# Bias products in eight pieces, and value projections around the last turnings of norm 2

## Chip, cores and metric

One Trainium2 chip. The program runs on eight cores, core c on row c of the batch (4096 tokens of 1024 features), with no exchange between them. The metric is the device time of the slowest core, in microseconds, as the median of several runs.

## The reference

Two pre-norm layers, each of attention and a feed-forward network, around a float32 residual stream. Cut to what matters here:

```python
x = x + sigmoid_attention(layernorm(x))      # layer 0: 16 heads, causal, signs on q, k, v
x = x + swiglu(layernorm(x))                 # int weights / 127, hidden 3072
# layer 1, attention, on n = layernorm(x):
q, k, v = split(n @ W_qkv + b_qkv)           # 1024 each
scores = (q @ k.T) / 512 * band_mask         # the last 256 positions, no softmax
x = x + layer_norm(scores @ v) * ln_w + ln_b
x = x + ternary_linear(quantise(layernorm(x)))
```

Since there is no softmax, q @ k.T is taken as n A n.T with A = Wq Wk.T (`product`). The biases add two vectors, Wk.T bq and Wq.T bk with their low-order parts (the two columns of `b2`), and one scalar bq . bk. These are the "products of A's factors with the biases".

## The kernel before

The tokens are worked through in eight blocks of 512. A block b goes through: attention of layer 0 (kinds `qk`, `av`, `oe`, `ot`), norm 1 (`a1`, `b1`, `t1`), gates and up projections (`g`, `u`, 24 each), down projections (`y`, 24), norm 2 (`a2`, `b2`, `t2`, one per tile of 128 tokens), the queries through A (`q`, 8) and one row for the bias (`r`), the value projections (`v`, 8), band scores (`s`), band sums (`o`) and the rest of layer 1. In a norm, `a` is the statistics (VectorE) and the reciprocal root (GpSimd), `b` the normalisation (VectorE, to `xnt`), `t` the turning of the tile on TensorE and VectorE's copy of it (for norm 2 into `kl`). A `v` with index i projects tile i % 4 onto half i // 4 of the features.

All engines walk one list of such items. `order()` makes it. Each stream of items is laid between two points of a common axis (block b's attention lies from b to b + 1), an item at its share of the stream's cost (`merged_at`); the first block's start is merged in this way alone. From block 1 on, `placed` deals the other items out between the visits of attention, by `tensor_time` of each, at a pace that makes them come out even. So the dense part of block b lies between the attention visits of block b + 1, and the preparation of block b + 2 (`pa`, `pb`, `pt`, `ks`: the normalisation, turning and storing of its keys and values) is mixed in.

The items that the change touches:

- At the start of the program, A's product is made in 16 units `pr` (8 matmuls of 512 columns each), mixed with block 0's last attention, norm 1 of block 0 and the preparation of block 1. After unit 15, `pc` makes all bias products in one go: 272 matmuls of two columns (`bias_products`), into one bank. VectorE then combines them in eight small operations (`cq`, `wtk`, `bb`), which the queries and the row of block 0 use.
- In `dense_items`, norm 2's tiles 0 and 1 are dealt with beside the down projections; tiles 2 and 3 follow the last of these, and then queries, row and values:

```python
    for kind, i in (("a2", 2), ("a2", 3), ("b2", 2), ("b2", 3), ("t2", 2), ("t2", 3)):
        out.append((1.4, (kind, b, i)))
    out += [(1.8, ("q", b, o)) for o in range(8)]
    out.append((1.8, ("r", b, 0)))
    out += [(1.8, ("v", b, i)) for i in range(8)]
```

The first query waits for all four copied tiles. ScalarE copies queries and the row out of their banks, VectorE the values (line 1337) and the band scores.

Banks: outside the last stages there are three (`F`) for everything but attention. `Plan` gives an item the bank that was used longest ago; one that must stay is listed in `held`, as the two of the down projections are for six units.

Weights: a ring of five slots (`WRING`). A load goes, in the order of first use, into the slot whose last user comes first, and is asked for when that user is done: by SyncE for bf16 copies in device memory (`wb`, `ad`), by GpSimd where int32 or float32 is converted on the way (gates, up and values in block 0, some of them in block 1). Each query load serves two units; two value loads together serve four, as each value unit reads both.

On GpSimd, after each normalisation of norm 2, the layer-norm bias of layer 1 is added to the tile of x (line 740).

Of the kernel before, what the change touches and what calls it, by code (L numbers as in the profile page):

```python
# [100 lines left out]
def dense_items(b):  # L101
    out = []
    for h in range(NH):
        out += [(1.8, ("g", b, h)), (1.8, ("u", b, h))]

    if b == LAST:
        return out
    beside = dict(enumerate((("a2", 0), ("a2", 1), ("b2", 0), ("b2", 1), ("t2", 0), ("t2", 1)), 14))
    for n in range(24):
        out.append((1.8, ("y", b, n)))  # L110
        if n in beside:
            kind, i = beside[n]
            out.append((0.2, (kind, b, i)))
    for kind, i in (("a2", 2), ("a2", 3), ("b2", 2), ("b2", 3), ("t2", 2), ("t2", 3)):
        out.append((1.4, (kind, b, i)))
    out += [(1.8, ("q", b, o)) for o in range(8)]
    out.append((1.8, ("r", b, 0)))
    out += [(1.8, ("v", b, i)) for i in range(8)]
    js = range(6) if b else range(2, 6)
    out += [(0.9, ("s", b, j)) for j in js]  # L120
    return out
# [71 lines left out]

def tensor_time(kind, b, i):

    if kind in ("a1", "b1", "t1") or kind in ("a2", "b2", "t2") and i > 1:
        return 1.0
    if kind == "s":
        return 9 * (BANDS if b < LAST else HALVES)[i][2] / 2300
    if kind in ("q", "r") and b == LAST:  # L200
        return 0.9
    if kind == "ot":
        return 0.5
    return {"pt": 0.5, "t1": 0.5, "t2": 0.5, "t3": 0.5, "pr": 1.8, "pc": 4.0, "g": 1.8, "u": 1.8,
            "y": 1.8, "q": 1.8, "r": 1.8, "v": 1.8, "o": 0.65, "z": 1.8}.get(kind, 0.0)


# [29 lines left out]

def order():
    spread = lambda items: [(1.0, i) for i in items]
    product = [(1.8, ("pr", 0, n)) for n in range(16)] + [(4.0, ("pc", 0, 0))]  # L240
    seq = prep_items(0)[:4] + [("fa", 0, 0)] + prep_items(0)[4:]
    seq += [("w0", 0, 0), ("rc", 0, 0)] + [("wx", 0, n) for n in range(6)]
    seq += merged((0.0, 1.0, attention_items(0)), (0.9, 1.7, product), (1.001, 1.5, norm_items("1", 0)),
                  (1.3, 1.75, spread(prep_items(1))))
    streams = [(1.03, 1.35, spread([("wx", 0, n) for n in range(6, 12)])),
               (1.12, 1.28, spread([("tu", 0, i) for i in range(2)])),
               (1.46, 1.54, spread([("tu", 0, i) for i in range(2, 4)]))]
    for b in range(NB):
        if b > 1:
            start = b - AHEAD[b - 1]  # L250
            streams.append((start - 0.45, start - 0.12, spread(prep_items(b))))
        if b:
            streams.append((b + 1 - LEAD + 0.002, b + 1.002, norm_items("1", b)))
        streams.append((b + 1, b + 2 if b < LAST else b + 1.57, dense_items(b)))
        streams.append((b + 2, b + (2.36 if b < LAST - 1 else 2.5), late_items(b) if b < LAST else spread(last_items())))
    rest = merged_at(*streams)
    for b in range(1, NB):
        lo, hi = 1.12 if b == 1 else b - AHEAD[b - 1], b + 1 - AHEAD[b]
        part = [item for at, item in rest if lo <= at < hi]
        seq += [item for at, item in rest if at < lo] if b == 1 else []  # L260
        seq += placed(part, attention_visits(b))
    return seq + [item for at, item in rest if at >= hi]
# [62 lines left out]
class Plan:  # L325


    def __init__(self):
# [11 lines left out]
        left, turns, held, n = [-1] * BANKS, [0] * BANKS, [], 0  # L340
# [11 lines left out]
        for item in base:  # L352
            kind, b, i = item
            if kind in HALF and kind != "hy":
                assert not held
                take((kind[1:], b, i))
            if kind in USES_BANK:
                if item not in self.use:
                    take(item)
                self.use[item].number = n  # L360
                n += 1
            if kind in ("y", "hy") and i % 6 == 0 and not held:
                held = [take(("y", b, i, 0))]
                held.append(take(("y", b, i, 1)))
            if kind == "hy" and i % 6 == 5:
                self.use["y", b, i - 5, 0].number, n = n, n + 1
            if kind == "y":
                if i % 6 == 5:
                    first, second = (self.use["y", b, i - 5, k] for k in (0, 1))
                    if first.number is None:  # L370
                        first.number, n = n, n + 1
                    second.number = n
                    for k in (0, 1):
                        left[held[k]] = place[item]
                    held = []
                self.slice[item] = n
                n += 1
            if item[0] in NORMS:
                self.job[item] = len(self.job)
            for one in loads_of(*item):  # L380
                self.load.setdefault(one, Load(one)).last = item
# [225 lines left out]
def wait_free(e, G, u):  # L607

    wait(e, G.fr[u.bank], u.turn)
# [238 lines left out]
def tensor_program(G, t):  # L848
    P = G.plan
# [97 lines left out]
                          stop=oc == 7)  # L947
        mm.then_inc(G.pf, 1)

    def bias_products(u):  # L950

        bq, bk = G.b2
        F = G.F[u.bank]
        for n in range(8):
            for oc in range(8):
                k0 = oc % 2 * 1024 + n * 128
                t.matmul(F[:, 2 * n:2 * n + 2], G.wk_at[oc // 2][:, k0:k0 + 128], bq[:, oc, :],
                         start=oc == 0, stop=oc == 7)
            for oc in range(8):
                w0 = (n % 2 * 8 + oc) * 128  # L960
                t.matmul(F[:, 16 + 2 * n:18 + 2 * n], G.wq_at[n // 2][:, w0:w0 + 128], bk[:, oc, :],
                         start=oc == 0, stop=oc == 7)
        for n in range(16):
            mm = t.matmul(F[0:1, 32:34], bq[:, n // 2, n % 2:n % 2 + 1], bk[:, n // 2, :],
                          start=n == 0, stop=n == 15)
        mm.then_inc(G.pf, 1)

    def scored(b, load, half, w0, u, part):

# [35 lines left out]
    for item in P.seq:  # L1005
# [6 lines left out]
        if kind == "qk":  # L1012
            scores(b, i)
        elif kind == "av":
            sums(b, i)
        elif kind == "y":
            if i < 6 and part[0] == 0:
                wait_freed(t, G, ("u", b, 4 * i + 3))
            down(b, i, part)
        if kind not in USES_BANK:  # L1020
            continue
        u, loads = P.use[kind, b, i], loads_of(kind, b, i)
# [28 lines left out]
            wait_free(t, G, u)  # L1051
            product(i, u)
        elif kind == "pc":
            t.wait_ge(G.b2d, 4)
            wait_free(t, G, u)
            bias_products(u)
        elif kind == "r":
            wait_free(t, G, u)
            row(b, i if b == LAST else None, u)
# [7 lines left out]
            scored(b, loads[0], i // 8 if b == LAST else None, 1024 * (i % 2), u, part)  # L1067
        elif kind == "v":
            if part[0] == 0:
                wait_free(t, G, u)  # L1070
            k0 = (4 * b + i % 4) % 6 * 128
            token_rows(lambda dc: G.kl[:, dc, k0:k0 + 128], loads, u, part)
# [338 lines left out]
```

## Time and profile before

| | us |
|---|---|
| runs, median of 3 | 2461.2 |
| lowest of the runs | 2456.4 |
| profiled execution | 2454.9 |
| its slowest core's span (core 5) | 2453.2 |
| spans of the eight cores | 2437.0 to 2453.2 |
| TensorE busy (92% of the span) | 2245.9 |
| ScalarE busy (51%) | 1240.3 |
| VectorE busy (50%) | 1225.5 |
| GpSimd busy (13%) | 313.6 |

The profile shows the slowest core of one execution. The mean granted clock of the cores is 0.970 to 0.975 of full speed. DMA engines are at 90% or more of their time in the first 245 us or so, and at 40 to 80% for most of the rest. Names in the rows: PE is TensorE, PEld its weight loads, DVE VectorE, ACT ScalarE, POOL GpSimd; L946 is line 946 of the kernel. A number in brackets behind a row is the idle time of the engine before it, and what ended it.

### The profile page before, as it was taken

What the parts mean: (1) busy time and instruction counts of PE and PEld (TensorE: products, weight loads), DVE (VectorE), ACT (ScalarE), POOL (GpSimd) and SP (SyncE); (2) the same over time, 40 slices, a digit from 0 to 9 for tenths busy, and PEclk for the clock granted to TensorE, in tenths of its full rate; (3) what the DMA queues carried; (4) which work ended last, traced back from release to release, by engine and by line L of the source; (5) the groups of instructions that cost most, each with busy time, mean ns of one, the idle gap of its engine ahead of it and who ended that gap; (6) DMA issues with size and microseconds to landing.
All of it is one profiled execution on the core that took longest, in us unless ns stands there. A gap on an engine that the chain in (4) does not pass through costs nothing.

```text
span 2453.2 us, 44823 instructions; the slowest of 8 cores (2437.0 to 2453.2 us)
## 1 busy us (share of the span) xinstructions
PE 2245.9 (92%) x13202; PEld 943.0 (38%) x13202; DVE 1225.5 (50%) x2302; ACT 1240.3 (51%) x1517; POOL 313.6 (13%) x327
## 2 busy tenths in 40 slices
PE   4779889998999999998999999999999999999976
PEld 2433343334443333333333344333333333344443
DVE  5444547533673537535475253652434631348355
ACT  3223235333554356555666656767668777641012
POOL 3110112101110201102010020110110100201022
PEclk9899989999999999999999999999999999999998
DMA  9999877784567743476335763346733356423664
GB/s 182 193 173 189 263 164 164 173 286 160 136 168 206 269 130 116 154 242 201 98 122 164 228 202 104 121 133 208 242 121 112 117 176 187 154 70 128 223 223 163
DMA packets 143633, 421.32 MB, mean 172 GB/s; under 512 B 15600, under 2 KB 27888, under 8 KB 143088
## 3 DMA queue, kind: packets, MB, share of 16 engines
q1 hardware_dynamic: 130272, 364.98, 46.4%
q0 software_dynamic: 13136, 53.48, 13.3%
q8 instruction: 124, 2.03, 0.3%
q14 instruction: 101, 0.83, 0.1%
HBM read 410.01 MB, written 58.72 MB: 191 GB/s over the span
## 4 chain that ended last, share of the span: by engine, by line
PE 75%; DVE 10%; DMA 7%; issue 6%; ACT 2%; POOL 0%; DVEq 0%; SPq 0%; ACTq 0%; POOLq 0%
PE F L901 20%; PE F L927 11%; PE S L862 10%; PE O L878 9%; PE F L911 8%; PE F L972 5%; DMA w<-wgu 3%; PE F L886 2%; PE S L901 2%; DMA wb<-w 2%; ACT at L783 1%; PE F L989 1%; DMA w<-wb 1%; PE F L998 1%; PE F L891 1%
## 5 line engine op out<-in xcount | busy, mean ns | idle before, releaser
L783 ACT ACTIVATE at<-S 128x1024 bf16<-128x1024 f32 (+3 forms) x1152 | 1034.3, 952 | 776.6 <-PE S L862 775.1
L901 PE MATMUL F<-fq,w 128*128 128x512 bf16 x2784 | 662.0, 382 | 24.3 <-DMA w<-wgu 18.0
L901 PEld LDWEIGHTS F<-fq,w 128*128 128x128 bf16 x2784 | 252.8, 98 | 385.0 <-issue 121.0
L927 PE MATMUL F<-w,h 128*128 128x512 bf16 x1440 | 342.0, 380 | 12.0 <-DMA w<-wb 9.0
L862 PE MATMUL S<-qh,kv 64*128 64x512 bf16 (+1 forms) x2240 | 332.4, 370 | 15.8 <-ACT at L783 10.1
L719 POOL TENSOR_TENSOR rs<-ve,half 128x1 f32<-128x1 f32 x160 | 105.3, 659 | 1643.8 <-DVE ve L1110 1636.2
L878 PE MATMUL O<-at,kv 128*64 128x512 bf16 (+1 forms) x2240 | 284.9, 374 | 10.4 <-DVE at L1237 8.2
L1327 DVE SCALAR_TENSOR_TENSOR sg<-F,sg 128x512 f32<-128x512 f32 x175 | 120.8, 690 | 274.9 <-ACT sg L814 273.9
L927 PEld LDWEIGHTS F<-w,h 128*128 128x128 bf16 x1440 | 129.4, 98 | 196.0 <-issue 62.6
L814 ACT ACTIVATE sg<-F 128x512 f32<-128x512 f32 x175 | 105.1, 601 | 159.9 <-PE F L901 152.3
L878 PEld LDWEIGHTS O<-at,kv 128*64 128x64 bf16 x2240 | 105.4, 110 | 179.7 <-issue 123.6
L862 PEld LDWEIGHTS S<-qh,kv 64*128 64x128 bf16 x2240 | 77.6, 94 | 246.2 <-issue 238.0
L1333 DVE TENSOR_TENSOR h<-sg,F 128x512 bf16<-128x512 f32 x173 | 118.6, 686 | 93.3 <-PE F L901 89.8
L1237 DVE TENSOR_TENSOR at<-at,tri 128x256 bf16<-128x256 bf16 x256 | 71.5, 291 | 129.6 <-ACT at L783 124.3
L972 PE MATMUL F<-kl,w 128*128 128x512 bf16 (+1 forms) x632 | 122.8, 347 | 14.3 <-DVE kl L1302 14.3
L911 PE MATMUL F<-w,fm 128*128 128x512 bf16 x472 | 117.7, 385 | 6.5 <-DVE fm L1302 3.2
L1337 DVE TENSOR_TENSOR vl<-F,c_bv 128x512 bf16<-128x512 f32 x59 | 40.7, 691 | 159.9 <-PE F L911 159.5
L1281 DVE SCALAR_TENSOR_TENSOR x<-F,x 128x512 f32<-128x512 f32 x60 | 41.2, 690 | 145.2 <-PE F L927 145.2
L911 PE MATMUL F<-w,kl 128*128 128x512 bf16 x472 | 112.9, 386 | 0.8 <-DMA w<-wb 0.8
L1105 DVE BATCH_NORM_STATS2 st<-x 128x6 f32<-128x512 f32 x132 | 90.8, 688 | 16.3 <-ACT x L842 11.7
L744 POOL TENSOR_TENSOR x<-x,c_bias 128x1024 f32<-128x1024 f32 x32 | 76.2, 2382 | 127.1 <-DVE h L1128 84.8
L1106 DVE BATCH_NORM_STATS2 st<-x 128x6 f32<-128x512 f32 x132 | 89.1, 675 | 0.0
(175 smaller groups left out, 1800.6 us busy)
## 6 DMA issues: line engine op xcount, KB each, us to landing
w<-wb SPq DMA_DIRECT2D x400, 512.0 KB, 4.5
kv<-kvd SPq DMA_DIRECT2D x280, 256.0 KB, 3.6
w<-wgu POOLq DMA_DIRECT2D x60, 512.0 KB, 9.5
w<-ad SPq DMA_DIRECT2D x36, 512.0 KB, 4.5
XOUT<-x SPq DMA_DIRECT2D x32, 512.0 KB, 5.3
x<-XIN SPq DMA_DIRECT2D x28, 512.0 KB, 7.3
wb<-w SPq DMA_DIRECT2D x28, 512.0 KB, 7.0
wb<-wd POOLq DMA_DIRECT2D x12, 512.0 KB, 42.6
```

Of the source, the lines that this page charges most:

```text
L719: e.tensor_tensor(out=G.rs[J % JOBS][:], in0=G.ve[J % JOBS][:], in1=G.half[:], op=ALU.pow).then_inc(G.lp, 1)
L783: a.activation(out=G.at[g % ATS][:, :, 0:n], in_=G.S[g % 2][:, :, 0:n], func=AF.Sigmoid, scale=0.5).then_inc(G.sa, 1)
L814: a.activation(out=G.sg[i % 2][:], in_=F[:], func=AF.Sigmoid, scale=1.0 / 127.0).then_inc(G.sd, 1)
L862: mm = t.matmul(G.S[g % 2][:, h, 0:512 - q0], keys[r, p % 4 * 128:p % 4 * 128 + 128], Q[r, q0:512], start=True, stop=True)
L878: mm = t.matmul(G.O[64 * h:64 * h + 64, q0:512], values[:, 64 * h:64 * h + 64], G.at[g % ATS][:, h, 0:512 - q0], start=p == 0, stop=p == 4 ...
L901: mm = t.matmul(G.F[u.bank][:], weights(load)[:, w0 + dc * 128:w0 + dc * 128 + 128], G.fq[:, dc, :], start=dc == 0, stop=dc == 7)
L911: mm = t.matmul(G.F[u.bank][:], tile(dc), weights(loads[dc // 4])[:, dc % 4 * 512:dc % 4 * 512 + 512], start=dc == 0, stop=dc == 7)
L927: mm = t.matmul(G.F[u.bank][:], G.h[:, h0:h0 + 128], weights(load)[:, j * 512:j * 512 + 512], start=n % 6 == 0 and j == 0, stop=n % 6 == 5 ...
L972: mm = t.matmul(G.F[u.bank][:, lo:hi], weights(load)[:, w0 + dc * 128:w0 + dc * 128 + 128], keys, start=dc == 0 and lo == 0, stop=dc == 7 ...
L1105: v.bn_stats(out=st[:, 0:6], in_=row[:, 0:512])
L1327: v.scalar_tensor_tensor(out=G.sg[i % 2][:], in0=F[:], scalar=1.0 / 127.0 / 127.0, in1=G.sg[i % 2][:], op0=ALU.mult, op1=ALU.mult).then_in ...
L1333: v.tensor_tensor(out=G.h[:, i * 512:(i + 1) * 512], in0=G.sg[i % 2][:], in1=F[:], op=ALU.mult).then_inc(freed, 1)
```

## The change

The bias products are cut into eight pieces, one per n of the loop, kinds `px` 0 to 6 and `pc`. One stands behind each of the product's units 8 to 15 in the product's stream; the last also makes the scalar. Their bank is taken at the first piece and held to the last. In the dense part, the norm steps of tiles 2 and 3 are followed by values 0 and 1, then the turnings of tiles 2 and 3, values 2 to 6, the queries, the row and value 7. Their weights in the merge and their prices in `tensor_time` become smaller. Each value unit now waits for the copied tile that it reads.

```diff
-    for kind, i in (("a2", 2), ("a2", 3), ("b2", 2), ("b2", 3), ("t2", 2), ("t2", 3)):
-        out.append((1.4, (kind, b, i)))
+    out += [(0.7, (kind, b, i)) for kind, i in (("a2", 2), ("a2", 3), ("b2", 2), ("b2", 3))]
+
+    out += [(1.8, ("v", b, i)) for i in range(2)]
+    out += [(0.7, ("t2", b, i)) for i in (2, 3)]
+    out += [(1.8, ("v", b, i)) for i in range(2, 7)]
     out += [(1.8, ("q", b, o)) for o in range(8)]
-    out.append((1.8, ("r", b, 0)))
-    out += [(1.8, ("v", b, i)) for i in range(8)]
+    out += [(1.8, ("r", b, 0)), (1.8, ("v", b, 7))]
...
-    if kind in ("a1", "b1", "t1") or kind in ("a2", "b2", "t2") and i > 1:
+    if kind in ("a1", "b1", "t1"):
         return 1.0
+    if kind in ("a2", "b2", "t2") and i > 1:
+        return 0.2
...
-    product = [(1.8, ("pr", 0, n)) for n in range(16)] + [(4.0, ("pc", 0, 0))]
+
+    product = [(1.8, ("pr", 0, n)) for n in range(8)]
+    for n in range(8):
+        product += [(1.8, ("pr", 0, 8 + n)), (0.5, ("px", 0, n) if n < 7 else ("pc", 0, 0))]
...
+            if kind == "px" and i == 0:
+                held = [take(("pc", 0, 0))]
+            if kind == "pc":
+                held = []
...
-    def bias_products(u):
+    def bias_products(n, u):
...
-        for n in range(8):
-            for oc in range(8):
-                k0 = oc % 2 * 1024 + n * 128
-                t.matmul(F[:, 2 * n:2 * n + 2], G.wk_at[oc // 2][:, k0:k0 + 128], bq[:, oc, :],
-                         start=oc == 0, stop=oc == 7)
...
+        for oc in range(8):
+            k0 = oc % 2 * 1024 + n * 128
+            t.matmul(F[:, 2 * n:2 * n + 2], G.wk_at[oc // 2][:, k0:k0 + 128], bq[:, oc, :],
+                     start=oc == 0, stop=oc == 7)
...
+        if n == 7:
+            for k in range(16):
+                mm = t.matmul(F[0:1, 32:34], bq[:, k // 2, k % 2:k % 2 + 1], bk[:, k // 2, :],
+                              start=k == 0, stop=k == 15)
+            mm.then_inc(G.pf, 1)
...
+        elif kind == "px":
+            if i == 0:
+                t.wait_ge(G.b2d, 4)
+                wait_free(t, G, P.use["pc", 0, 0])
+            bias_products(i, P.use["pc", 0, 0])
...
         elif kind == "v":
             if part[0] == 0:
+                wait_freed(t, G, ("t2", b, i % 4))
                 wait_free(t, G, u)
```

## Rows read from the trace of the kernel before

**Rows 1.** Page, part 4: the chain that ended last, by engine.
```profile
PE 75%; DVE 10%; DMA 7%; issue 6%; ACT 2%; POOL 0%; DVEq 0%; SPq 0%; ACTq 0%; POOLq 0%
```

**Rows 2.** Waits of PE: line, who ended them; us in total, times, longest.
```profile
PE F L886 <- DVE xnt L1116: 28.0, 11, 5.3
...
PE F L901 <- DMA w<-wgu: 18.0, 9, 4.5
```

**Rows 3.** Timeline of PE, 71 to 115 us: start, us, engine, line, operation.
```profile
71.96 8.80 PE L946 MATMUL F<-h,vl 128*128 128x512 bf16 x40
...
92.89 1.89 PE L946 MATMUL F<-h,kl 128*128 128x512 bf16 x8 [1.70 <-DVE fq L1302]
...
104.28 0.33 PE L961 MATMUL F<-b2k,vl 128*128 128x2 bf16 x7 [4.55 <-issue]
...
114.20 1.01 PE L886 MATMUL F<-idb,kl 128*128 128x128 bf16 x8 [5.59 <-issue]
```

**Rows 4.** Windows there: stretch, us; PE, PEld, DVE, ACT, POOL busy; PEclk, DMA, GB/s.
```profile
104.28:114.20 9.92, 4.33 (x128) 4.04 (x129) 2.14 (x10) 0.00 (x0) 0.96 (x1) 0.51 0.81 212
114.20:118.00 3.80, 3.80 (x16) 1.84 (x17) 0.69 (x1) 0.00 (x0) 0.91 (x1) 0.50 1.06 251
```

**Rows 5.** PE's instruction queue: page, part 3; then 101 to 102 and 111 to 112 us.
```profile
q8 instruction: 124, 2.03, 0.3%
...
q8 instruction: 1, 0.02, 7.5%
...
q8 instruction: 1, 0.02, 5.7%
```

**Rows 6.** Windows from the last down matmul to the first query, blocks 0 to 6.
```profile
298.61:311.31 12.70, 5.13 (x50) 3.21 (x49) 11.01 (x19) 2.81 (x4) 6.84 (x5) 0.78 0.83 213
569.35:580.69 11.34, 4.87 (x46) 3.44 (x45) 9.05 (x18) 1.94 (x2) 5.15 (x4) 0.77 0.54 182
848.20:860.25 12.05, 5.50 (x50) 3.35 (x49) 10.91 (x18) 3.88 (x4) 5.72 (x4) 0.80 0.51 175
1137.21:1149.04 11.83, 5.63 (x50) 3.78 (x50) 10.86 (x18) 4.00 (x5) 6.18 (x4) 0.71 0.43 139
1445.55:1457.38 11.83, 6.13 (x62) 3.15 (x61) 10.86 (x17) 5.83 (x7) 6.18 (x4) 0.95 0.68 196
1772.33:1785.00 12.67, 8.35 (x66) 4.05 (x65) 10.21 (x18) 7.55 (x8) 6.24 (x4) 0.87 0.71 209
2119.48:2131.63 12.15, 7.42 (x49) 2.85 (x49) 10.66 (x15) 7.55 (x8) 6.31 (x4) 0.86 0.39 121
sum 84.57, PE 43.01 PEld 23.82 DVE 73.55 ACT 33.56 POOL 42.62; mean PE 6.14 PEld 3.40 DVE 10.51 ACT 4.79 POOL 6.09
```

**Rows 7.** Windows of the 5 us behind them, first and last; PE busy, PEclk.
```profile
311.31:316.00 4.69, 4.69 (x20) 0.50 0.64 165
...
2131.63:2137.00 5.37, 5.37 (x25) 0.68 0.01 2
```

**Rows 8.** Timelines of DVE and PE at the end of norm 2, block 3.
```profile
1143.00 1.53 DVE L1116 TENSOR_SCALAR xnt<-x,mv,rs 128x1024 bf16<-128x1024 f32 x2
...
1146.81 0.68 DVE L1302 COPY kl<-F 128x1024 bf16<-128x1024 bf16 x1
...
1149.04 1.86 PE L972 MATMUL F<-kl,w 128*128 128x512 bf16 x4 [2.26 <-DVE kl L1302]
```

**Rows 9.** Timelines of DVE and POOL in block 0.
```profile
306.14 2.75 DVE L1116 TENSOR_SCALAR xnt<-x,mv,rs 128x1024 bf16<-128x1024 f32 x1 [0.51 <-POOL rs L719]
...
283.53 1.28 DVE L1281 SCALAR_TENSOR_TENSOR x<-F,x 128x512 f32<-128x512 f32 x2
...
283.99 2.36 POOL L740 TENSOR_TENSOR x<-x,c_lnb 128x1024 f32<-128x1024 f32 x1
```

**Rows 10.** Timeline of DVE, a value's evacuation; DMA issues, 270 to 350 us.
```profile
342.66 0.69 DVE L1337 TENSOR_TENSOR vl<-F,c_bv 128x512 bf16<-128x512 f32 x1 [1.03 <-PE F L911]
...
w<-wv POOLq DMA_DIRECT2D x4, 512.0 KB, 7.6
```

More of the change, by code:

```diff
@@ L203, in tensor_time @@
         return 0.5
-    return {"pt": 0.5, "t1": 0.5, "t2": 0.5, "t3": 0.5, "pr": 1.8, "pc": 4.0, "g": 1.8, "u": 1.8,
+    return {"pt": 0.5, "t1": 0.5, "t2": 0.5, "t3": 0.5, "pr": 1.8, "px": 0.5, "pc": 0.5, "g": 1.8, "u": 1.8,
             "y": 1.8, "q": 1.8, "r": 1.8, "v": 1.8, "o": 0.65, "z": 1.8}.get(kind, 0.0)
@@ L948, in product @@
         mm.then_inc(G.pf, 1)
-    def bias_products(u):
+    def bias_products(n, u):
         bq, bk = G.b2
         F = G.F[u.bank]
-        for n in range(8):
-            for oc in range(8):
-                k0 = oc % 2 * 1024 + n * 128
-                t.matmul(F[:, 2 * n:2 * n + 2], G.wk_at[oc // 2][:, k0:k0 + 128], bq[:, oc, :],
-                         start=oc == 0, stop=oc == 7)
[L959 to L966, printed above, removed]
+        for oc in range(8):
+            k0 = oc % 2 * 1024 + n * 128
+            t.matmul(F[:, 2 * n:2 * n + 2], G.wk_at[oc // 2][:, k0:k0 + 128], bq[:, oc, :],
+                     start=oc == 0, stop=oc == 7)
+        for oc in range(8):
+            w0 = (n % 2 * 8 + oc) * 128
+            t.matmul(F[:, 16 + 2 * n:18 + 2 * n], G.wq_at[n // 2][:, w0:w0 + 128], bk[:, oc, :],
+                     start=oc == 0, stop=oc == 7)
+        if n == 7:
[3 more added lines that the diff above has]
+            mm.then_inc(G.pf, 1)
     def scored(b, load, half, w0, u, part):
@@ L1053, in tensor_program @@
         elif kind == "pc":
-            t.wait_ge(G.b2d, 4)
-            wait_free(t, G, u)
-            bias_products(u)
+            bias_products(7, u)
         elif kind == "r":
```

## Prediction

> **What bounds the kernel now.** I read the chain that ended last first: three quarters of it are TensorE's own work, so an idle microsecond of TensorE that no other engine replaces is worth nearly a microsecond of the end [rows 1]. Then TensorE's waits: the two large ones that lie inside the kernel are for normalised rows of VectorE (xnt, 28.0 us in 11 waits) and for the gate and up weights (18.0 us in 9) [rows 2]. Then the timeline of the two places that the diff touches.
>
> Place one is the end of A's product in block 0. The bias products are very short, and TensorE stops twice: 4.55 us in the middle of them, 5.59 us behind them, both put down to "issue", that is to nothing that the profile shows [rows 3]. Between the stops it ran 128 matmuls and 129 weight loads, 257 instructions, in 4.33 us of work, 34 ns a pair [rows 4]. TensorE's instruction queue brought 124 packets of 2.03 MB, 16 KB each; one ran at 101, one at 111 us [rows 5], each some 3 us before TensorE went on (104.28, 114.20). So a stop is a wait for the next packet of some 256 instructions, which very small matmuls eat faster than it comes. Afterwards the granted clock is 0.50, the 1.2 GHz level, until 118 us [rows 4].
>
> Place two is the end of norm 2 in blocks 0 to 6: from the last down matmul to the first query matmul TensorE is busy for 43.01 of 84.57 us, so it idles 41.6 us, 4.3 to 7.6 a block; VectorE is busy for 73.55 of them [rows 6]. There VectorE bounds: residuals, two statistics, two normalisations, two copies of turned tiles, one behind the other. In block 3 the two normalisations begin at 1143.00, the first copy only at 1146.81, and the queries at 1149.04 [rows 8]. After the wait TensorE runs its next 5 us at a granted clock of 0.50 to 1.00 (seven stretches, 0.50 in the first, 0.68 in the last) [rows 7].
>
> **Part one: the bias products in eight pieces.** No matmul is added or removed (8 x 16 + 16). By the planner's rule (a stream's items are set at their share of its cost between its ends, and the product's total stays 32.8) the order behind unit 7 is: turn 0, unit 8, piece 0, unit 9, turn 1, piece 1, unit 10, piece 2, turn 2, unit 11, turn 3, piece 3, turn pt 0, unit 12, piece 4, unit 13, piece 5, pt 1, unit 14, piece 6, unit 15, pt 2, pt 3, piece 7. A unit takes 1.73 us (8.80 us less the last matmul's tail, for five) [rows 3], a piece of 16 some 0.5, a turning of eight 0.5 (1.01 at half the clock).
>
> The instructions: piece 0 to pt 0 hold about 256, one packet: four pieces, three units and four turnings, 2.0 + 5.2 + 2.0 = 9.2 us in place of the 4.33 of the burst; the packet behind it has four units, and lasts 10. From 104.28 to 114.20 is 9.92 us, the shortest distance between two packets' beginnings that the trace has. So of the second stop at most a microsecond remains. The first is open: when its packet was asked for cannot be read. Bound below: it comes at 101 whatever TensorE does. By my count TensorE is then through with the packet before at 94.7, waits until 104.3, runs the last four units partly at the low clock and reaches the gates at some 116 us, against 115 now (114.20 and a turning): no gain, up to 3 us of loss. Bound above: it is asked for as TensorE eats, so it comes early too, and 10.1 us of stops and some 2 of low clock go. I take the middle, 5 us at the gates.
>
> The Trainium skill (Runtime: NRT & Kernel Launch, Instruction fetch mechanics) says that instructions come in blocks of 256 and that the next is fetched while the current one runs, so that crossing is mostly hidden. The trace agrees on the size (257 between the stops) and not on "hidden" (4.55 and 5.59 us). By the rule the spread pieces would not stop at all, which is a rival below.
>
> The pieces' bank is held from piece 0 to piece 7, so the units and turns there share two banks instead of three. VectorE is the late one: turn 3 must wait for turn 2's copy, and the same engine already held unit 13 for 1.70 us at 92.89 [rows 3]. I put the extra at 1 us, within the bounds above. VectorE's eight small operations behind the pieces move behind the last key copies, and nobody waits for them before the queries.
>
> What of the 5 us lasts: behind the gates come the loads that convert weights, and TensorE waits 18.0 us for them [rows 2]. A start that is earlier does not make them shorter, so I keep about half, **3 us**, bounds -3 and +12.
>
> **Part two: two value projections ahead of the last turnings, five behind them.** Each is 8 matmuls of 512 columns, the unit of 1.73 us. The work is moved, not changed. v0 and v1 need only turned tiles 0 and 1, which are ready, so 3.46 us fall into the wait. Behind them v2 needs one copied tile, where the first query needs four: it may start a copy and a turning earlier, some 0.9 us. Against it stand VectorE's two evacuations of v0 and v1, 0.69 us each [rows 10], now ahead of the copies in its order, and turning 3, which needs v0's bank. Where VectorE is held up between normalisation and copy (block 3: 1144.5 to 1146.8 [rows 8]) they fit in; elsewhere they cost 1.4 less the 0.9. Over the seven blocks I count 0.3 won.
>
> The planner's prices: four norm steps fall from 1.0 to 0.2 and two turnings too, and 3.6 for v0 and v1 come in ahead of them, so from the last down unit to the last turning it counts 4.8 instead of 6.0. About 1.2 us less of attention lies there, of which I count 0.8 as lost cover, done later at no cost but no longer in the wait. A block: 3.46 + 0.3 - 0.8 = 3.0; times seven, **21 us**, half of the 41.6 us that idle. Bounds: no gain, if VectorE's chain grows by what TensorE does more; 41.6, if all of the wait goes.
>
> The low clock: the tails and the 5 us behind them together cost about 21 us of matmul time that full speed would not have: busy time x (1 - granted clock) gives 7.4 over the tails [rows 6] and 14 over the seven stretches behind (2.3 in the first, 1.7 in the last) [rows 7]. Two to four microseconds of idle will remain in blocks 0 to 4, so I take back 3 us; bounds 0 and 21.
>
> Costs. The weights of v0 now need to be there a query stage sooner: they load into the slots of the down units 19 and 20, so three units (5.2 us) and some attention lie between. A converted load of wv took 7.6 us [rows 10]; that is block 0 alone, 0 to 3 us, and I take 0. The same loads hold two slots until v7, behind the queries, leaving three for the four query loads: each serves two units (3.5 us of TensorE and the attention between), and the third and fourth are asked for five units ahead. Nothing, unless the queue is late. SyncE's and GpSimd's loads keep their order to TensorE's units. The band scores now have only v7 (1.73 us) between them and ScalarE's copies of the last query and of the row, where eight units lay: up to 0.5 us a block, I take 2 us. The wait added to each v (64 in all) is met when it is reached, except at v2.
>
> **Sum.** 3 + 21 + 3 - 2 = 25 us. The profiled execution took 2454.9 us, with a span of 2453.2; it becomes 2430. The median of the runs stands 6 us higher (2461.2, the lowest 2456.4), so I forecast **2436 us**, 1.0% less. Two per cent, about what a measurement here tells from no change, would be 49 us.
>
> **Rivals.**
> *It does little.* VectorE bounds the tail, and what is put into TensorE's wait only moves the wait: the evacuations and the copies behind them grow the chain, turning 3 waits for v0's bank, attention's masks queue behind. For it: 73.55 of 84.57 us of VectorE busy [rows 6]. Against it: TensorE's added 3.46 us need only 1.4 of VectorE. Then 7 us come from part two and 1 from part one: 2453 us.
> *More than I count.* Packets arrive in time and the shorter wait keeps the 2.4 GHz level: 12 us from part one, 21 + 13 from part two: 2415 us. For it: the spread packet lasts 9 to 10 us against 9.92. Against it: the loads behind the gates, and the idle that remains.
> *Slower: v0's and v1's evacuations stretched by GpSimd.* At this very place GpSimd adds the layer-norm bias to x, and VectorE's normalisation took 2.75 us beside it in block 0 [rows 9], 0.77 in block 3 (1.53 for two) [rows 8]. If the evacuations are stretched so, 2 us each, a block's 3.0 us become a loss of 1.0, 7 in all; with the 2 us before the band scores and nothing from part one that is 2470 us. It decides from 1.5 us of stretch for each evacuation. Against it: the residual update, also from a bank and float32 rows, took 1.28 us for two while GpSimd added [rows 9].
>
> The Trainium skill (SBUF — State Buffer, Who interferes with whom) has it that a VectorE operation with one SBUF input outside the two-port modes does not contend with GpSimd; the evacuation reads one input from PSUM. The trace agrees with the residual update's time, and I give the rival little.
>
> **Chances.** Forecast (2425 to 2447) 0.52; does little (2447 to 2461) 0.24; more (below 2425) 0.15; slower 0.09. The range from 2411 to 2464 takes in both ends of the middle cases and leaves out the deep end of "more" and most of "slower". Faster by over 2% (under 2412): 0.06, the deep end of "more". Slower by over 2% would need 2510 and is no case that I can build: 0.03. The rest, 0.91, lies within 2%.
>
> **What would show it.** Part one right: no "issue" stop of TensorE between 80 and 118 us, gates before 110 us; wrong: a stop of some 9 us near 95. Part two right: 16 to 22 us of idle left over the seven tails, L1337 of 0.69 us ahead of the last kl copies, and the value units where the waits on xnt stood; wrong: waits as long as before at turning 3 and at v2, or a wait for w at v0. The forecast fails most easily if stops that I take as independent are filled by the next wait: weights in blocks 0 to 2, or ScalarE's copies ahead of the band scores.

## Result and profile after

| | before | after |
|---|---|---|
| median of the runs beside each other, us | 2456.9 (14 runs) | 2476.2 (14 runs) |
| profiled execution, us | 2454.9 | 2463.8 |
| span of its slowest core, us | 2453.2 | 2462.1 |
| TensorE busy, us | 2245.9 | 2246.5 |

The ratio of the times is **1.0047 [1.0032, 1.0061]**: slower by half a per cent, some 12 us, where I had forecast 1.0% less. (The ratios here leave out executions in which some cores ran at a lower clock; the medians contain them.) The time lies above the range that I gave.

The chain that ended last, by engine, answers to [rows 1]: TensorE's share is two points lower, VectorE's and "issue" one higher each.

```profile
PE 73%; DVE 11%; DMA 7%; issue 7%; ACT 2%; POOL 1%; DVEq 0%; SPq 0%; ACTq 0%; POOLq 0%
```

**The end of A's product** [rows 3]. TensorE's timeline of the kernel after:

```profile
104.95 0.34 PE L971 MATMUL F<-b2k,kl 128*128 128x2 bf16 x8
105.22 0.32 PE L975 MATMUL F<-b2k,b2q 128*1 128x2 bf16 x7
106.56 0.36 PE L975 MATMUL F<-b2k,b2q 128*1 128x2 bf16 x9 [1.02 <-issue]
107.24 18.70 PE L912 MATMUL F<-fq,w 128*128 128x512 bf16 x80 [0.32 <-issue]
135.97 4.42 PE L912 MATMUL F<-fq,w 128*128 128x512 bf16 x10 [10.03 <-DMA w<-wgu]
```

The two stops of 4.55 and 5.59 us have become 1.02 and 0.32, and the gates begin at 107.24 instead of 115. Eighty matmuls later TensorE waits 10.03 us for a weight load.

Both profiles show the slowest core, and the cores differ. The stops between 80 and 118 us add up to 2.9 to 10.1 us on the eight cores before (median 5.7) and to 0.6 to 2.8 after (median 1.7); the core of [rows 3] has the longest. The gates begin at 106.1 to 115.0 us before (median 109.1) and at 106.1 to 112.0 after (median 107.7). So the pieces shorten the stops on the usual core too, but it gains less than the 7.8 us that the two timelines suggest.

**TensorE's waits** [rows 2]: line, who ended them; us in total, times, longest.

```profile
PE F L912 <- DMA w<-wgu: 27.2, 7, 10.0
...
PE F L897 <- DVE kst L1306: 17.8, 6, 4.9
PE F L922 <- DVE kl L1317: 15.7, 6, 3.7
...
PE F L912 <- DVE h L1348: 6.6, 8, 1.4
...
PE F L897 <- DVE xnt L1131: 3.6, 2, 1.9
```

The 28.0 us for normalised rows are down to 3.6. In their place the last turnings wait for the copy of a turned tile of the preparation (kst), and the gates for h, VectorE's product of gate and up (no such wait at the gates before). The wait for copied tiles (kl) is not new: value 2 has taken it over from the first query, where it was as long before:

```profile
PE F L972 <- DVE kl L1302: 14.3, 8, 3.5
```

**The tails.** Windows from the last down matmul to the first unit behind the last turning; columns as in [rows 4]:

```profile
307.20:317.60 10.40, 7.12 (x58) 3.55 (x56) 9.86 (x18) 2.86 (x4) 5.61 (x4) 1.00 1.02 198
...
1149.00:1164.50 15.50, 10.58 (x77) 5.06 (x76) 13.22 (x21) 4.38 (x7) 6.32 (x4) 0.78 0.57 200
...
sum 96.85, PE 59.03 PEld 28.51 DVE 88.83 ACT 31.73 POOL 43.32; mean PE 8.43 PEld 4.07 DVE 12.69 ACT 4.53 POOL 6.19
```

TensorE idles 37.8 us in them, 41.6 before [rows 6], although two value units now lie inside. VectorE is busy for 88.83 of 96.85 us. VectorE's timeline at the end of norm 2 of block 3 [rows 8]:

```profile
1155.85 3.85 DVE L1131 TENSOR_SCALAR xnt<-x,mv,rs 128x1024 bf16<-128x1024 f32 x2 [0.38 <-PE F L922]
1159.62 0.68 DVE L1306 COPY kst<-F 128x1024 bf16<-128x1024 bf16 x1
1160.22 0.67 DVE L1352 TENSOR_TENSOR vl<-F,c_bv 128x512 bf16<-128x512 f32 x1
1160.82 1.73 DVE L1252 TENSOR_TENSOR at<-at,tri 128x256 bf16<-128x256 bf16 x2
1162.47 0.68 DVE L1352 TENSOR_TENSOR vl<-F,c_bv 128x512 bf16<-128x512 f32 x1
1163.07 0.67 DVE L1317 COPY kl<-F 128x1024 bf16<-128x1024 bf16 x1
```

The turning of tile 2 waits here for the first of these copies (kst), which stands behind both normalisations in VectorE's order: the bank that it needs still holds a turned tile of the preparation.

**Stage by stage.** Which core is the slowest, and when its block 0 ends (299 to 317 us), varies from run to run. The later gate stages hardly vary where the order is the same: from block 3 on they agree to 0.15 us. The down stages vary more (345.1 and 338.7 us over five blocks in two runs of one kernel, e4 and e18). So I sum five whole blocks, from the last down matmul of block 1 to that of block 6, and cut each in four. Windows of the kernel before: the sum from the last down matmul to the first band score, then the last gate stage (first gate to first down matmul) and the sum of the five.

```profile
sum 319.98, PE 276.55 PEld 125.05 DVE 131.54 ACT 177.27 POOL 39.12; mean PE 55.31 PEld 25.01 DVE 26.31 ACT 35.45 POOL 7.82
...
1860.96:2044.54 183.58, 180.89 (x1050) 67.81 (x1049) 89.48 (x160) 139.94 (x166) 13.81 (x12) 1.00 0.44 138
sum 807.97, PE 801.57 PEld 306.98 DVE 443.19 ACT 539.94 POOL 74.95; mean PE 160.31 PEld 61.40 DVE 88.64 ACT 107.99 POOL 14.99
```

The same of the kernel after:

```profile
sum 309.57, PE 265.29 PEld 119.00 DVE 135.59 ACT 165.49 POOL 41.76; mean PE 53.06 PEld 23.80 DVE 27.12 ACT 33.10 POOL 8.35
...
1872.59:2058.97 186.38, 184.37 (x1081) 69.56 (x1082) 91.33 (x166) 144.37 (x172) 14.05 (x12) 1.00 0.44 138
sum 825.18, PE 813.13 PEld 310.89 DVE 449.41 ACT 552.92 POOL 75.93; mean PE 162.63 PEld 62.18 DVE 89.88 ACT 110.58 POOL 15.19
```

Up to the band scores the kernel after is 10.4 us shorter, 2.1 a block; in the gate stages, which the diff does not seem to touch, it is 17.2 longer. The lengths alone mislead, for attention has moved: TensorE's busy time falls by 11.3 us in the first stretch and rises by 11.6 in the gates. Its idle time goes from 43.4 to 44.3 us in the first and from 6.4 to 12.1 in the gates. So against the kernel before no idle time was saved on the way to the band scores, and the gates lost on top. This table is the measure of the experiments below (sums over five blocks, us; w is the merge weight of the norm steps, p their price in `tensor_time`):

| | w | p | down to band scores | to gates | gates | downs | all |
|---|---|---|---|---|---|---|---|
| before | 1.4 | 1.0 | 320.0 | 78.4 | 808.0 | 343.8 | 1550.1 |
| after | 0.7 | 0.2 | 309.6 | 77.5 | 825.2 | 342.3 | 1554.5 |
| e3, old order | 0.7 | 0.2 | 323.6 | 78.3 | 825.0 | 343.1 | 1569.9 |
| e18, values moved | 1.4 | 1.0 | 299.2 | 77.7 | 807.1 | 338.7 | 1522.7 |
| e9, values moved | 1.4 | 0.2 | 308.0 | 77.6 | 816.2 | 338.1 | 1539.9 |
| e14, values moved | 0.7 | 1.0 | 305.2 | 77.6 | 822.1 | 346.3 | 1551.1 |
| e15, as e14, sum kept | 0.7 | 1.0 | 307.9 | 77.7 | 808.3 | 340.8 | 1534.6 |
| e17, after, sum kept | 0.7 | 0.2 | 308.7 | 77.6 | 817.8 | 341.5 | 1545.5 |

The table does not hold the whole loss. The two spans differ by 8.9 us: the kernel after ends block 1 8.5 us later, the five blocks add 4.4, and the rest is 4.0 shorter. When block 1 ends differs more than that between the cores of one run (558.0 to 571.2 us before), so the first of these figures is not put down to the change here. As the median over the eight cores the five blocks add 7.6 us (1554.4 for 1546.8).

### The profile page after: what moved, and what is told of

The parts are those of the page before. It is cut to its first block, busy times and chain, and to the rows that moved or that the text cites. A ratio compares the mean times of both kernels' runs of the same rounds, so it can differ in the third digit from the quotient of the medians.

```text
span 2462.1 us, 44887 instructions; the slowest of 8 cores (2444.7 to 2462.1 us)
## 1 busy us (share of the span) xinstructions
PE 2246.5 (91%) x13202; PEld 939.1 (38%) x13202; DVE 1236.6 (50%) x2302; ACT 1242.0 (50%) x1517; POOL 320.9 (13%) x327
## 4 chain that ended last, share of the span: by engine, by line
PE 73%; DVE 11%; DMA 7%; issue 7%; ACT 2%; POOL 1%; DVEq 0%; SPq 0%; ACTq 0%; POOLq 0%
PE F L912 20%; PE F L938 11%; PE S L873 10%; PE O L889 9%; PE F L922 7%; PE F L983 4%; DMA w<-wgu 4%; PE F L897 2%; PE S L912 2%; DVE st L1120 2%; DMA w<-wb 1%; DVE st L1121 1%; PE F L1000 1%; PE F L1009 1%; PE F L902 1%
## 5 line engine op out<-in xcount | busy, mean ns | idle before, releaser
L938 PE MATMUL F<-w,h 128*128 128x512 bf16 x1440 | 343.2, 381 | 10.4 <-DMA w<-wb 6.2
L730 POOL TENSOR_TENSOR rs<-ve,half 128x1 f32<-128x1 f32 x160 | 112.6, 705 | 1659.9 <-DVE ve L1125 1659.9
L922 PE MATMUL F<-w,kl 128*128 128x512 bf16 x472 | 122.0, 404 | 17.4 <-DVE kl L1317 15.7
L1258 DVE TENSOR_SCALAR of<-O,c_bvv 128x512 f32<-128x512 f32 x64 | 47.9, 748 | 157.4 <-PE O L889 156.9
L983 PE MATMUL F<-kl,w 128*128 128x512 bf16 (+1 forms) x632 | 113.1, 332 | 6.7 <-DMA w<-ad 4.8
L1252 DVE TENSOR_TENSOR at<-at,tri 128x256 bf16<-128x256 bf16 x256 | 78.2, 321 | 73.3 <-ACT at L794 68.0
L1120 DVE BATCH_NORM_STATS2 st<-x 128x6 f32<-128x512 f32 x132 | 90.8, 688 | 16.1 <-ACT x L853 11.6
```

What stands on the lines that cost most here:

```text
L730: e.tensor_tensor(out=G.rs[J % JOBS][:], in0=G.ve[J % JOBS][:], in1=G.half[:], op=ALU.pow).then_inc(G.lp, 1)
L922: mm = t.matmul(G.F[u.bank][:], tile(dc), weights(loads[dc // 4])[:, dc % 4 * 512:dc % 4 * 512 + 512], start=dc == 0, stop=dc == 7)
L938: mm = t.matmul(G.F[u.bank][:], G.h[:, h0:h0 + 128], weights(load)[:, j * 512:j * 512 + 512], start=n % 6 == 0 and j == 0, stop=n % 6 == 5 ...
L983: mm = t.matmul(G.F[u.bank][:, lo:hi], weights(load)[:, w0 + dc * 128:w0 + dc * 128 + 128], keys, start=dc == 0 and lo == 0, stop=dc == 7 ...
L1120: v.bn_stats(out=st[:, 0:6], in_=row[:, 0:512])
```

## Experiments

My first theory after the result (R): the planner's lower numbers for the norm steps, not the moved work, make the loss. Rivals: VectorE's chain eats the gain of the moved values (V); the pieces disturb the start (P). All ratios are to the kernel before, with 95% intervals.

### Which part of the change

**e1_pieces**: the pieces alone; `dense_items`, the norm steps' prices and the wait of `v` as before.

> The bias products in pieces, the dense part as before. Theory V (the whole loss comes from norm 2's tail, where VectorE's chain grew; in block 0 the gain of some 8 us at the gates is only turned into waits for gate and up weights): ratio to before 0.999 to 1.001, the gates begin near 107 us, waits for w<-wgu in block 0 up by 7 to 10 us. Theory P (the loss comes from the pieces: the stores of A's product leave 5 us later and meet those of the keys and values, so block 1's attention begins 4 us later and block 0 ends later): ratio 1.002 to 1.005, block 1's first scores near 144 us, block 1's gates 4 to 5 us later than before. Theory R (prices): as V.

0.9992 [0.9961, 1.0022]. P called for 1.002 to 1.005, of which the interval just touches the edge; with e2 below, which loses without the pieces, it falls. In its trace the wait for gate weights has grown to 15.57 us: what the stops gave is waited for later. The longest such wait between 115 and 146 us is 4.3 to 18.0 us on its eight cores, and at most 3.4 in the kernel before.

```profile
142.35 5.13 PE L908 MATMUL F<-fq,w 128*128 128x512 bf16 x16 [15.57 <-DMA w<-wgu]
```

**e2_values**: the second part alone, with its new numbers; product and pieces as before.

> The value projections moved, with their waits and prices; the bias products in one go as before. Theory V: ratio 1.003 to 1.006; each tail's first copy into kl comes 2 to 4 us later after the last down unit than before, and the two value units that lie in front win nothing. Theory P: ratio 0.999 to 1.001. Theory R (the new prices deal attention out otherwise and lose it elsewhere): ratio 1.003 to 1.006, with the loss outside the tails.

1.0036 [1.0012, 1.0059]: this part makes the loss.

**e3_prices**: the order of before, only the numbers.

```diff
-        out.append((1.4, (kind, b, i)))
+        out.append((0.7, (kind, b, i)))
...
-    if kind in ("a1", "b1", "t1") or kind in ("a2", "b2", "t2") and i > 1:
+    if kind in ("a1", "b1", "t1"):
         return 1.0
+    if kind in ("a2", "b2", "t2") and i > 1:
+        return 0.2
```

> The new prices alone (0.7 in the merge, 0.2 per norm step in the dealing out), the order within the dense part as before. Theory R: ratio 1.003 to 1.005, most of the loss. Theories V and P: ratio 0.999 to 1.002, since VectorE's chain in the tail keeps its order.

1.0102 [1.0062, 1.0142]: the numbers alone cost one per cent, more than R gave them.

**e4_values_old_prices**: the values moved and their wait added; 1.4 and 1.0 kept.

```diff
+    out += [(1.4, (kind, b, i)) for kind, i in (("a2", 2), ("a2", 3), ("b2", 2), ("b2", 3))]
...
+    out += [(1.8, ("v", b, i)) for i in range(2)]
+    out += [(1.4, ("t2", b, i)) for i in (2, 3)]
+    out += [(1.8, ("v", b, i)) for i in range(2, 7)]
...
```

> The value projections moved, at the old prices (1.4 and 1.0). Theory R: ratio 0.993 to 0.999, the gain that was forecast comes out. Theory V: ratio 1.002 to 1.006 as with the new prices, since masks, evacuations and the bank still stand ahead of the copies. Theory P: 0.999 to 1.001.

0.9880 [0.9835, 0.9926]. R holds, with a larger gain than it said, and V falls: VectorE is as busy in the tails as in the kernel after, and the gain comes all the same. The seven tails, with 72 score matmuls in them before and 68 after, now hold 140, and TensorE idles 23.1 us:

```profile
sum 105.10, PE 82.00 PEld 37.55 DVE 90.75 ACT 53.48 POOL 43.40; mean PE 11.71 PEld 5.36 DVE 12.96 ACT 7.64 POOL 6.20
```

**e18_values_again**: the same kernel, later, beside e15 and e17.

> The kernel with the values moved at old weights and prices once more, for a narrower interval on the chip of its neighbours: 0.987 to 0.991 (0.988 before, between 0.9835 and 0.9926).

0.9885 [0.9862, 0.9908]. Its windows (down to band scores; last gate stage; gates):

```profile
sum 299.23, PE 263.50 PEld 120.82 DVE 135.65 ACT 177.81 POOL 41.16; mean PE 52.70 PEld 24.16 DVE 27.13 ACT 35.56 POOL 8.23
...
1844.68:2028.12 183.44, 178.63 (x1032) 67.88 (x1048) 89.46 (x160) 139.82 (x166) 13.82 (x12) 1.00 0.44 138
sum 807.14, PE 791.97 PEld 307.13 DVE 443.09 ACT 539.54 POOL 75.02; mean PE 158.39 PEld 61.43 DVE 88.62 ACT 107.91 POOL 15.00
```

The last gate stage is that of before to 0.14 us (183.58); in the kernel after it took 186.38. (Some matmul records are missing here and in e17, 1032 for 1048 weight loads in this stage, so TensorE's busy times of these two are not compared.)

**e8_after_old_prices**: the kernel after, with 1.4 and 1.0.

> The changed kernel with the planner's old weights (1.4 in the merge) and prices (1.0) for the norm steps and turnings, so: pieces, moved values, old prices. If the two parts add as they did one by one (pieces 0.9992, moved values at old prices 0.988): 0.987, some 2425 to 2445 us, with a wait of TensorE for gate and up weights near 136 us of some 10 us. If pieces and moved values disturb each other (the start of block 0 lies otherwise, other attention falls into the first tails): 0.993 or more.

0.9900 [0.9882, 0.9918]: both parts of the change with the old numbers are a gain of one per cent. Between this and the kernel after lie only the numbers: 1.5%, some 36 us.

### Which number, and where it costs

**e9_values_time_02**: as e4, price 0.2, merge weight 1.4.

> Values moved, merge weight of the norm steps kept at 1.4, only their price in the dealing (tensor_time) lowered to 0.2. If it is this price alone that takes attention's visits out of the tails: as with both lowered, 1.002 to 1.006, with some 70 score matmuls in the seven tails. If the merge weight has a share of its own (it moves the norm steps among the streams' other items): between 0.988 and 1.000.

0.9969 [0.9959, 0.9979]: the price is a part of it, not all. Its tails hold 72 score matmuls for the 140 of e4, and TensorE idles 40.3 us:

```profile
sum 101.03, PE 60.73 PEld 30.04 DVE 92.79 ACT 32.99 POOL 43.81; mean PE 8.68 PEld 4.29 DVE 13.26 ACT 4.71 POOL 6.26
```

**e14_values_merge_07**: as e4, merge weight 0.7, price 1.0.

> Values moved, price in the dealing kept at 1.0, only the merge weight lowered to 0.7; it completes the four combinations (both old 0.988, both new 1.0036, only the price new 0.9969). If the two act apart from one another: about 0.995 (0.988 and the 0.007 between the two kernels with the low price), and its cost is the last turning of the preparation ahead of value 0, seen as a wait at the last turnings for the copy kst of 15 us or more in 5 or 6 waits. If the merge weight costs only where attention's cover is gone too: 0.987 to 0.990.

1.0014 [0.9999, 1.0028]: worse than either expectation, and not for the reason given. The tails' waits for kst stayed at 5.4 us in 3 at the turnings. The table has it elsewhere: its gate stages take 822.1 us for 807.1, and TensorE idles 16.2 us in them for 6.4 in the kernel before. There it waits for VectorE's h, as in the kernel after:

```profile
PE F L903 <- DVE h L1336: 7.2, 7, 1.9
...
sum 822.07, PE 805.83 PEld 307.92 DVE 442.45 ACT 538.60 POOL 74.96; mean PE 161.17 PEld 61.58 DVE 88.49 ACT 107.72 POOL 14.99
```

The reason lies in the merge. An item stands at its share of the stream's sum. With 4.2 less in the tail, each gate and up takes a larger share of the axis, and all of them stand elsewhere against the other streams (late items and norm 1, many of whose steps are VectorE's). The next two kernels keep the sum.

**e15_merge_07_sum_kept**: as e14, with the 4.2 laid on values 0 and 1. From the first gate to the first down, the items of blocks 2 to 6 stand in the very order of before.

```diff
-    out += [(1.8, ("v", b, i)) for i in range(2)]
+    out += [(3.9, ("v", b, i)) for i in range(2)]
```

> Values moved, price 1.0, norm steps at the low merge weight 0.7, and the 4.2 that they lose laid on values 0 and 1 (3.9 each for 1.8), so that the sum of the stream is as before and the items from the first gate to the first down projection stand in the very order of before. If the low weight costs by what it does to the gate stage: as the values moved at old prices, 0.986 to 0.992, gate stages of five blocks at 808 us. If it costs by the order inside the tail: 0.998 to 1.002, as with 0.7 alone, 1.0014.

0.9925 [0.9902, 0.9948], gates 808.3 us. The gate stage has its length back. What is left to e18 (0.4%, 8.6 us in the stretch to the band scores) is the order inside the tail, the only place where the two lists differ: here a turning of the preparation falls between the second normalisation and value 0, where in e18 it stands ahead of both normalisations. VectorE's copy of it moves along. In e18 it lies ahead of the pair, which runs in one go; in e15 the second normalisation waits for GpSimd and then runs beside its addition. Block 3 of e18, then of e15:

```profile
1139.37 0.69 DVE L1294 COPY kst<-F 128x1024 bf16<-128x1024 bf16 x1
1139.98 1.53 DVE L1119 TENSOR_SCALAR xnt<-x,mv,rs 128x1024 bf16<-128x1024 f32 x2
...
1143.92 0.81 DVE L1119 TENSOR_SCALAR xnt<-x,mv,rs 128x1024 bf16<-128x1024 f32 x1
1145.24 2.75 DVE L1119 TENSOR_SCALAR xnt<-x,mv,rs 128x1024 bf16<-128x1024 f32 x1 [0.51 <-POOL rs L721]
```

The pair is stretched so in three of the seven tails of before and e18, in five of e15 and in six of the kernel after. What that alone costs is not isolated.

**e17_after_sum_kept**: the kernel after, with the same edit.

> The changed kernel whole, only values 0 and 1 at 3.9 in the merge, so that the sum is that of before. If the gate stage is what the low weight costs: 0.995 to 0.998, as the low price with the old weights (0.9969), gate stages of five blocks at 816 us for 825. If the order inside the tail is: 1.003 to 1.006, no change to the changed kernel.

0.9963 [0.9943, 0.9982], against 1.0047: **one number, on two items of the planner's list, turns the slower kernel into a faster one.** (It shifts the order inside the tail too, but the stretch to the band scores gains only 0.9 us by that; the gates gain 7.4.) Its last gate stage, the sum of the gate stages and its waits for h:

```profile
1862.17:2047.47 185.30, 181.71 (x1063) 69.47 (x1082) 91.01 (x166) 144.34 (x172) 14.24 (x12) 1.00 0.45 138
sum 817.83, PE 801.96 PEld 310.15 DVE 449.32 ACT 552.38 POOL 76.77; mean PE 160.39 PEld 62.03 DVE 89.86 ACT 110.48 POOL 15.35
```
```profile
PE F L912 <- DVE h L1348: 1.2, 2, 0.7
```

The 10 us above before that remain in the gates (817.8 for 808.0) are the low price's: e9 has them too (816.2). In the last gate stage there are 172 of ScalarE's operations for 166: attention that the tail no longer holds.

**e10_values_time_17**: as e4, price 1.7.

> Values moved, merge weight kept at 1.4, price in the dealing raised from 1.0 to 1.7. If a tail's idle time is what attention does not cover (22.9 us of it were left at 1.0 over seven tails, with 124 score matmuls in them): more visits fall into the tails, idle there under 12 us, and the time at 0.980 to 0.985. If the visits are only taken from other places that need them as much, or their scores pile up ahead of ScalarE: 0.987 to 0.995, no better than at 1.0.

0.9946 [0.9931, 0.9962]: too high a price loses as well. Score matmuls in the tails rise from 140 to 180, their idle time stays (24.9 us), and the down stages grow to 351.3 us.

**e13_order_before_time_17**: the order of before, price 1.7.

> The order of before, only the price of the norm steps in the dealing raised from 1.0 to 1.7. If attention's visits are as good a cover as value projections: the seven tails' idle time falls from 41 to 25 us or less, and the time to 0.988 to 0.993. If visits moved into the tails are taken from places that need them (as the value order with 1.7 was no better than with 1.0): 0.996 to 1.003.

1.0003 [0.9988, 1.0018]. The tails idle 34.6 us instead of 41.6. Over five blocks the stretch to the band scores gains 4.9 us and the gates 6.4, and the down stages lose 7.3 (351.1), where TensorE waits for the residual:

```profile
PE F L929 <- DVE x L1283: 10.4, 5, 4.3
```

That was 1.8 us in 2 before. Attention alone, moved about by the price, brought no gain here; the value projections did.

**e12_two_values**: as e4, but values 2 to 7 behind the queries and the row, as before.

> Old prices; only values 0 and 1 go ahead of the last turnings, values 2 to 7 stay behind the queries and the row as before. If the gain of the moved values is the two products in the wait: 0.987 to 0.990, as with all moved. If values 2 to 6 have a share of their own (v2 may start two copies earlier than the first query; the queries' copies of ScalarE come later): 0.992 to 0.996, and TensorE waits at the first query for kl some 1 us a block more.

0.9923 [0.9902, 0.9944]. The stretch to the band scores is 306.8 us, between before (320.0) and e18 (299.2); the queries wait 12.1 us for kl in 6 waits. So by the middle values 0 and 1 carry roughly two thirds, values 2 to 6 the rest; but the intervals of e12 and e18 overlap a little.

### The late stores, and GpSimd

**e7_pieces_late_ad**: as e1, with the sixteen stores of A's product (SyncE) put off.

```diff
-        elif kind == "pr" and i == 15:
+        elif kind == "u" and b == 0 and i == 18:
             for n in range(16):
```

> The pieces alone (part one), and A's product's sixteen stores issued at the 19th up projection of block 0 instead of behind the product's last unit. If these stores are what delays the key stores, the gate and up weights and the loads of block 1 behind the gates, so that the earlier gates only wait longer: the wait for gate and up weights near 136 us falls from about 10 us to 5 or less, and the time is 2 to 5 us shorter than with the pieces alone, 0.997 to 0.998. If the converted loads themselves are the bound there: the same wait, 0.999 to 1.000.

0.9980 [0.9965, 0.9994]. The first wait for gate weights is shorter:

```profile
131.33 6.40 PE L908 MATMUL F<-fq,w 128*128 128x512 bf16 x16 [5.89 <-DMA w<-wgu]
```

Between 115 and 146 us the longest of these waits is 0 to 5.9 us on its eight cores (4.3 to 18.0 in e1). So these stores do compete with the gate weights. Whether the time gains by it is not shown: the interval overlaps that of e1.

**e16_old_prices_late_ad**: as e8, with the late stores.

> Both parts of the change at old weights and prices, and the stores of A's product put off to the 19th up projection. If the late stores give here what they gave to the pieces alone (0.9980 for 0.9992): 0.987 to 0.989. If what was saved at the gates of block 0 is waited for later anyway: 0.990, as without.

0.9867 [0.9841, 0.9893], the lowest ratio of all, 1.3% faster than before. First wait 2.61 us, 9.98 in e8. It overlaps e8 and e18, so what the late stores add stays open.

**e11_values_late_add**: as e4, GpSimd's bias additions to tiles 2 and 3 listed at the third query.

> Values moved at old prices, and GpSimd's addition of the layer-norm bias to tiles 2 and 3 put off from just behind the normalisation to the third query, so that it no longer lies beside VectorE's normalisation (2.75 us beside it, 0.77 without) and its masks of scores. If VectorE's chain still bounds the tails: 2 to 3 us a block less of it, of which the idle left (22.9 us over seven tails) can give 7 to 15 us: 0.982 to 0.985. If with attention as cover the chain is no longer what TensorE waits for: 0.987 to 0.989, no change to the values moved alone.

0.9914 [0.9892, 0.9937], no gain, and no test either. GpSimd's list had nothing in between, so it added as soon as the first normalisation was done, beside VectorE's next steps:

```profile
1138.64 5.12 POOL L743 TENSOR_TENSOR x<-x,c_lnb 128x1024 f32<-128x1024 f32 x2 [0.89 <-DVE xnt L1120]
```

To hold the addition back would take a wait; that wasn't tried.

## Why the prediction was wrong

**The failed step is "The planner's prices"**: "About 1.2 us less of attention lies there, of which I count 0.8 as lost cover". I charged the planner's two numbers 0.8 us a block, 5.6 in all. They cost about 36 us (e8 against after).
- *The price was mis-sized.* The cover that it takes from the wait is not 0.8 us a block: TensorE idles 23.1 us in the seven tails of e4 and 40.3 in those of e9, 2.5 a block more. In time, e9 against e18 is 0.8%, and 17.2 us over five blocks, 3.4 a block (2.2 against e4's profile); half of it in the stretch to the band scores, half in the gates, where the visits went. With the low merge weight the same price costs only 0.2% (e14 to e2), so the two do not simply add.
- *The merge weight had no term at all.* The weights are shares of a sum, and the sum sets every item of the block. Restoring it brings the changed kernel from 1.0047 to 0.9963 (0.8%, 21 us), and e14 from 1.0014 to 0.9925. Of the 21 us the five blocks hold 9.0, of e14's 22 they hold 16.5, most of it in the gates both times; where the rest lies is not shown. The order of e15 in the gates is that of before to the item, and from block 3 on its gate stages are those of before to 0.1 us.

**Part two's other terms held in their sum, and that is partly luck.** 3.46 for v0 and v1 and 0.3 for the rest, without lost cover, make 3.8 a block, 26 us; e18 gave 1.15%, 28 us, and 4.2 a block in the stretch to the band scores. But e12 gives v0 and v1 2.6 a block there and leaves 1.5 to values 2 to 6: the first term was too large and the 0.3 too small. In the kernel after that stretch is 2.1 a block shorter only because attention left it; TensorE idles there as long as before. Where the low numbers are the same on both sides the move does win: 1.0102 to 1.0036 (e3 to e2), 16 us, with 13.6 us of it in that stretch (323.6 to 310.0), 2.7 a block.

**Part one**: the mechanism is borne out, the 3 us are not told from nothing (0.9992, or 2 us, with an interval of 7 either way). The stops shrank on the median core of each of the six traces with pieces (0.9 to 2.3 us left, 5.7 to 8.0 in the twelve without), the gates of the profiled core began before 110, and in e1 and after the loads behind took much of it back. The sum of 10.1 us, which I took the middle of, was the worst of the eight cores. The pieces' bank cost 2.38 us at turning 3, as named, for the 1.70 before at a unit. Two beginnings of instruction packets are 9.81 and 9.54 us apart, a little less than the 9.92 that I called the shortest.

**The clock**: busy time x (1 - granted clock) over the tails is 5.4 us for 7.4, and over the 5 us behind them 10.9 for 13.2 (I had put 14): some 4 us back where I took 3. TensorE's busy time as a whole did not fall. **The band scores' 2 us**: no wait of theirs for ScalarE's last query is among TensorE's waits, only 1.6 us for the row, as before.

**The signs that I named** spoke against part two, rightly: 37.8 us of idle remained where I wanted 16 to 22, and waits at the last turnings (17.8 us) and at v2 (15.7) were left. But all of the signs lay in the two places that the diff touches. The longer gate stages are a third, and none would have shown them.

**The rivals.** "Slower" came nearest in number (2470), by luck: its mechanism fell, since the evacuations of v0 and v1 took 0.67 and 0.68 us. What GpSimd did stretch was VectorE's work beside them (below). "It does little" (2453) had part of the mechanism: VectorE's busy time in the tails did grow, and a turning did wait for a bank, tile 2's for the preparation's and not tile 3's for v0's. But with VectorE as busy and the old numbers the gain is there (e4, e18, e8).

## What to carry over

Where a list of work is laid out by weights, a changed weight moves everything that shares its sum: compare the whole order before and after, not only the place that was edited, and move work without touching the weights, or keep their sum. Sum the trace by stage over blocks that should be alike; where the same order gives the same stage to some 0.1 us, as the gates here from block 3 on, a few microseconds in a stage that nobody edited are a finding and not noise. Compare idle time and not length alone: a stage that gets shorter may only have handed work on. And read a stop on all cores before it is priced from one.

## What the hardware showed

Beside GpSimd's addition of two float32 rows, VectorE's two masks, with both inputs in SBUF, took 1.73 us for 0.57 (3.60 in e9), its addition of a bias into `qh`, one bf16 input from SBUF, 2.43 us for 0.34 (e11), and the second normalisation of a pair 2.75 us for 0.81 (e15). Its evacuations from PSUM there stayed at 0.67 to 0.68. The Trainium skill (SBUF — State Buffer, Who interferes with whom) has it that operations with two SBUF inputs contend with GpSimd, and that tensor_scalar can enter two-port modes that do, while one SBUF input outside these modes does not. The traces agree on all three: masks 1.73 for 0.57, `qh` 2.43 for 0.34, evacuations 0.68. I had reckoned with the evacuations alone. VectorE in e11, beside the addition shown above:

```profile
1139.13 2.43 DVE L1234 TENSOR_SCALAR qh<-kv,c_bvq 128x512 bf16<-128x512 bf16 x1
1141.48 0.68 DVE L1341 TENSOR_TENSOR vl<-F,c_bv 128x512 bf16<-128x512 f32 x1
```

Of the 10.1 us of instruction stops 1.34 are left with the pieces spread, and 2.29 at the same place in e16; 4.4 on the worst core of any such trace (e1). That is nearer to the rule of the Trainium skill (Runtime: NRT & Kernel Launch, Instruction fetch mechanics), that the next block comes while the current one runs, than to the middle that I took.
